# Expert lists and expert layers in one program, four row buffers, second bias by VectorE

### What does this kernel compute?

```python
h = vit_tower(x)            # 64 images, 197 tokens, D = 128, 4 layers
h = h + kernel_attention(layernorm(h))
x_flat = layernorm(h).reshape(N, 128)            # N = 64 * 197
probs = softmax(x_flat @ Wr, axis=0)             # over all rows, 8 experts
vals, idx = top_k(probs.T, 1024)                 # each expert takes its 1024 rows
hid = gelu(einsum('ecd,edf->ecf', x_flat[idx], W1) + b1[:, None, :], approximate=False)
out_e = einsum('ecf,efd->ecd', hid, W2) + b2[:, None, :]
output = zeros_like(x_flat).at[idx.reshape(-1)].add((vals[..., None] * out_e).reshape(-1, 128))
return h + output
```

### What was edited?

The two programs become one. `ffn` is gone; its tiles, semaphores and work stand behind the routing work in the same engine programs, with all 8 experts written out and no loop. GpSimd no longer makes `begun`: VectorE does, two experts ahead. GpSimd waits until the probabilities are saved to `table`, then gathers experts 0, 1 and 2, each as soon as its list is there, and from then on gathers expert e+3 before it scatters expert e; the rows have four buffers instead of two, and a scatter's first four transfers need only the first half of `y`. The transfers read `index_all` itself and not a copy. The bias `b2` is no longer a row matmul on TensorE: VectorE adds it, then multiplies by the weight. `b1` and `b2` of all experts and the weights of experts 0 and 1 are loaded at the start of the routing stage. TensorE's first `turn` waits for the seventh list, because it writes a PSUM bank that the lists use.

```diff
...
         CH4 = SL // 2
         GC = R + 1
         NG = 3
+        NX = 4
         M0 = P1 // 32 * 32
         table_rows = table.rearrange("b n w -> (b n) w")
         out_rows = out.rearrange("b n d -> (b n) d")
...
             begun = sb("begun", [128, 2, CAP], bf16)
             passed_by = sb("passed_by", [128, SL, R], bf16)
             place = sb("place", [128, SL])
+            w1 = sb("w1", [128, 2, F])
+            w2 = sb("w2", [128, 2, FC, D])
+            b1 = sb("b1", [128, E8, FC])
+            b2 = sb("b2", [128, E8, D])
+            x = sb("x_rows", [128, NX, SL, GW])
+            xT = sb("xT", [128, 2, 512])
+            hid = sb("hid_e", [128, 2, FC, 512])
+            y = sb("y_rows", [128, 2, SL, D])
             ps = pb("moe_ps", [128, 8, 512])
             dve_n, pe_n, exp_done, p_raw, pm_ready, p_saved = (sem(n) for n in (
...
             block = st.enter_context(nc.Block())
...
-            BANKS = (0, 6, 2)
+            BANKS = (0, 2, 5)
             @block.gpsimd
             def _(pool):
...
                 put(pool.tensor_copy(slot_row[:, :], slot_i32[:, :]), 8)
                 put(pool.iota(slot_i32[:, 0:SL], pattern=[[128, SL]], base=0, channel_multiplier=1), 9)
                 pool.tensor_copy(slot_of[:, :], slot_i32[:, 0:SL]).then_inc(consts_ready, 1)
+                pool.wait_ge(p_saved, 48)
+                def gather(e):
+                    if e >= NX:
+                        pool.wait_ge(y_ready, (e - NX) * 2 + 2)
+                    pool.wait_ge(idx_ready, e + 1)
+                    for i in range(SL):
+                        pool.indirect_dma_start(out=x[:, e % NX, i, :], out_offset=None, in_=table_rows,
+                                                in_offset=bass.IndirectOffsetOnAxis(ap=index_all[:, e, i:i + 1], axis=0)).then_inc(gathered[e % NX], 16)
+                def scatter(e):
+                    if e >= 1:
+                        pool.wait_ge(added, e * (SL * 16))
+                    for c in range(2):
+                        pool.wait_ge(y_ready, e * 2 + c + 1)
+                        for i in range(CH4 * c, CH4 * (c + 1)):
+                            pool.indirect_dma_start(out=out_rows, out_offset=bass.IndirectOffsetOnAxis(ap=index_all[:, e, i:i + 1], axis=0),
+                                                    in_=y[:, e % 2, i, :], in_offset=None, compute_op=ALU.add).then_inc(added, 16)
+                for e in range(NX - 1):
+                    gather(e)
                 for e in range(E8):
-                    if e == 0:
-                        pool.wait_ge(first_ready, 1)
-                    if e >= 2:
-                        pool.wait_ge(begun_used, e - 1)
-                    pool.tensor_scalar(begun[:, e % 2, :], slot_row[:, :], first[:, e:e + 1], None, ALU.is_ge).then_inc(begun_ready, 1)
+                    if e + NX - 1 < E8:
+                        gather(e + NX - 1)
+                    scatter(e)
+                pool.wait_ge(added, E8 * SL * 16)
             @block.sync
             def _(sp):
+                def load_expert(e):
+                    sp.dma_start(w1[:, e % 2, :], A["W1"][e]).then_inc(w_in[e % 2], 16)
+                    sp.dma_start(w2[:, e % 2, :, :], A["W2"][e].rearrange("(c p) d -> p c d", p=128)).then_inc(w_in[e % 2], 16)
+                sp.dma_start(b2[:, :, :], A["b2"].partition_broadcast(128)).then_inc(b_in, 16)
+                for e in range(E8):
+                    for f in range(FC):
+                        sp.dma_start(b1[:, e, f:f + 1], A["b1"][e, f * 128:(f + 1) * 128].rearrange("(p a) -> p a", a=1)).then_inc(b_in, 16)
+                load_expert(0)
+                load_expert(1)
                 sp.wait_ge(pm_ready, 1)
                 for t in range(2):
                     sp.dma_start(table[:, 1 + t * P1:1 + (t + 1) * P1, D:GW].rearrange("b p e -> p b e"),
...
                 sp.dma_start(table[:, 0:1, D:GW].rearrange("b p e -> p b e"),
                              pm[P1:R, :, :].rearrange("p (b t) e -> p b t e", t=2)[:, :, 0, :]).then_inc(p_saved, 16)
                 sp.wait_ge(p_saved, 48)
+                for e in range(2, E8):
+                    sp.wait_ge(down_ps, e * 2 - 2)
+                    load_expert(e)
             @block.scalar
             def _(act):
...
                 act.wait_ge(rise_ps, 1)
                 act.activation(rise[:, :, 0:R].rearrange("p (a e) j -> p a e j", a=2), ps[:, 4:6, 0:EH * R].rearrange("p a (e j) -> p a e j", j=R),
                                ACT.Copy).then_inc(rise_ready, 1)
+                act.wait_ge(b_in, 16 * (1 + E8 * FC))
+                for e in range(E8):
+                    for c in range(2):
+                        n = e * 2 + c
+                        act.wait_ge(xT_ps, n + 1)
+                        if n >= 2:
+                            act.wait_ge(up_ps, n * FC - FC)
+                        act.activation(xT[:, c, :], ps[:, 7 * c, :], ACT.Copy).then_inc(xT_ready, 1)
+                    for c in range(2):
+                        n = e * 2 + c
+                        if n >= 2:
+                            act.wait_ge(down_ps, n - 1)
+                        for f in range(FC):
+                            act.wait_ge(up_ps, n * FC + (f + 1))
+                            act.activation(hid[:, c, f, :], ps[:, 1 + f, :], ACT.Gelu, bias=b1[:, e, f:f + 1]).then_inc(hid_ready, 1)
             @block.tensor
             def _(pe):
...
                         last = pe.matmul(ps[:, BANKS[e % NG] + c // CH4, (c % CH4) * GC:(c % CH4 + 1) * GC],
                                          begun[:, e % 2, c * 128:(c + 1) * 128], rise[:, e, :], start=True, stop=True)
                     last.then_inc(reach_ps, 1)
-                    if e < E8 - 2:
-                        pe.wait_ge(reach_ps, e + 1)
-                        pe.sem_inc(begun_used, 1)
+                def turn(e, c):
+                    n = e * 2 + c
+                    if e == 0:
+                        pe.wait_ge(idx_ready, E8 - 1 + c)
+                    if c == 0:
+                        pe.wait_ge(gathered[e % NX], (e // NX + 1) * (SL * 16))
+                    if n >= 2:
+                        pe.wait_ge(xT_ready, n - 1)
+                    for s in range(4):
+                        last = pe.transpose(ps[:, 7 * c, s * 128:(s + 1) * 128], x[:, e % NX, 4 * c + s, 0:D], ident[:, :])
+                    last.then_inc(xT_ps, 1)
+                def up(e, c):
+                    n = e * 2 + c
+                    if c == 0:
+                        pe.wait_ge(w_in[e % 2], (e // 2 + 1) * 32)
+                    pe.wait_ge(xT_ready, n + 1)
+                    for f in range(FC):
+                        if n >= 1:
+                            pe.wait_ge(hid_ready, n * FC + (f + 1 - FC))
+                        pe.matmul(ps[:, 1 + f, :], w1[:, e % 2, f * 128:(f + 1) * 128], xT[:, c, :], start=True, stop=True).then_inc(up_ps, 1)
+                def down(e, c):
+                    n = e * 2 + c
+                    pe.wait_ge(hid_ready, n * FC + FC)
+                    if n >= 2:
+                        pe.wait_ge(summed, n - 1)
+                    for s in range(4):
+                        for f in range(FC):
+                            last = pe.matmul(ps[:, 5 + c, s * D:(s + 1) * D], hid[:, c, f, s * 128:(s + 1) * 128], w2[:, e % 2, f, :],
+                                             start=(f == 0), stop=(f == FC - 1))
+                    last.then_inc(down_ps, 1)
+                for e in range(E8):
+                    for stage in (turn, up, down):
+                        for c in range(2):
+                            stage(e, c)
             @block.vector
             def _(dve):
...
                 dve.tensor_tensor(upto[:, :, :], scan_a[:, :, :], taken_e[:, :, :], ALU.subtract).then_inc(upto_ready, 1)
                 dve.wait_ge(first_ps, 1)
                 dve.tensor_copy(first[:, :], ps[:, 3, 0:E8]).then_inc(first_ready, 1)
+                def begin(e):
+                    dve.tensor_scalar(begun[:, e % 2, :], slot_row[:, :], first[:, e:e + 1], None, ALU.is_ge).then_inc(begun_ready, 1)
+                dve.wait_ge(first_ready, 1)
+                begin(0)
+                begin(1)
                 for e in range(E8):
                     both = ps[:, BANKS[e % NG]:BANKS[e % NG] + 2, 0:CH4 * GC].rearrange("p a (c j) -> p a c j", j=GC)
                     by_bank = passed_by[:, :, :].rearrange("p (a c) j -> p a c j", a=2)
...
                         dve.wait_ge(place_ready, e)
                     dve.tensor_tensor(by_bank, both[:, :, :, 0:R], slot_of[:, :].rearrange("p (a c j) -> p a c j", a=2, j=1)
                                       .to_broadcast([128, 2, CH4, R]), ALU.is_le).then_inc(passed_ready, 1)
+                    if e + 2 < E8:
+                        begin(e + 2)
                     dve.wait_ge(passed_ready, e + 1)
                     if e >= 1:
                         dve.wait_ge(idx_ready, e)
...
```

(85 more changed lines are left out.)

### What does the profiler show before the change?

One profiled execution on the slowest core, in us unless ns is written; L12 is line 12 of the kernel. 1 busy time (PEld: TensorE's weight loads), 2 busy tenths in 40 slices (PEclk: granted clock), 3 DMA queues, 4 the chain that ended last, 5 costly groups with the idle time before them and its releaser, 6 DMA issues. The chain is left out here.

```text
span 3219.1 us, 87529 instructions
## 1 busy us (share of the span) xinstructions
PE 2881.1 (90%) x27838; PEld 2112.7 (66%) x27838; DVE 2224.1 (69%) x6057; ACT 1995.7 (62%) x3650; POOL 1552.6 (48%) x1794
## 2 busy tenths in 40 slices
PE   8779999999999999999999999999999968872785
PEld 8746666677666666866666668666666857761553
DVE  7647777778677776867777768777776868967100
ACT  6437777666677776657777656677775768840221
POOL 0245555325455552545555326455551357772577
PEclk9859999989899998989999979999997989985897
DMA  8433333302233332023333302233331001221233
GB/s 336 159 72 84 89 83 86 79 9 41 70 84 84 89 84 51 10 59 88 84 84 87 83 9 39 74 89 84 84 90 35 2 6 50 55 56 3 61 67 33
DMA packets 210643, 227.90 MB, mean 71 GB/s; under 512 B 53920, under 2 KB 196094, under 8 KB 210430
## 3 DMA queue, kind: packets, MB, share of 16 engines
q1 hardware_dynamic: 198840, 216.40, 27.4%
q0 software_dynamic: 11264, 8.66, 1.9%
q10 hardware_dynamic: 326, 0.15, 0.0%
HBM read 50.18 MB, written 17.51 MB: 21 GB/s over the span
## 5 line engine op out<-in xcount | busy, mean ns | idle before, releaser
L1035 DVE TENSOR_REDUCE negmax<-ps 99x4 f32<-99x792 f32 x1024 | 1004.9, 981 | 265.1 <-PE ps L738 256.2
L579 ACT ACTIVATE probs<-ps 99x792 f32<-99x792 f32 x1024 | 847.1, 827 | 343.7 <-PE ps L725 315.1
L725 PE MATMUL ps<-Q,K 49*99 49x198 f32 x4096 | 453.4, 301 | 63.9 <-ACT probs L579 59.6
L782 PE MATMUL ps<-probs,V 99*32 99x198 f32 (+1 forms) x8192 | 475.0, 351 | 0.0
L725 PEld LDWEIGHTS ps<-Q,K 49*99 49x99 f32 x4096 | 266.5, 167 | 231.2 <-ACT probs L579 104.7
L738 PE MATMUL ps<-K,Q 48*99 48x198 f32 x4096 | 378.9, 264 | 11.0 <-DVE negmax L1035 7.9
L478 POOL CAST hi<-xqk 128x396 fp32r<-128x396 f32 x256 | 132.7, 518 | 510.1 <-ACT xqk L558 500.6
L738 PEld LDWEIGHTS ps<-K,Q 48*99 48x99 f32 x4096 | 273.4, 168 | 25.7 <-DVE negmax L1035 14.8
L782 PEld LDWEIGHTS ps<-probs,V 99*32 99x32 f32 (+1 forms) x8192 | 221.5, 113 | 102.5 <-issue 5.8
L480 POOL TENSOR_TENSOR lo<-xqk,hi 128x396 fp32r<-128x396 f32 x256 | 268.4, 1048 | 20.5
L906 PEld LDWEIGHTS ps<-wfc,hid 128*99 128x99 f32 x2048 | 235.9, 166 | 33.1 <-issue 17.2
(11 more groups left out here) (246 smaller groups left out, 5593.9 us busy)
## 6 DMA issues: line engine op xcount, KB each, us to landing
Q<-hi SPq DMA_DIRECT2D x512, 99.0 KB, 3.4
K<-hi SPq DMA_DIRECT2D x512, 99.0 KB, 3.5
xt<-in_x SPq DMA_DIRECT2D x16, 2352.0 KB, 9.5
Q<-lo SPq DMA_DIRECT2D x256, 99.0 KB, 3.5
K<-lo SPq DMA_DIRECT2D x256, 99.0 KB, 3.5
out_dram<-h SPq DMA_DIRECT2D x64, 98.0 KB
table<-r_g SPq DMA_DIRECT2D x64, 98.0 KB
Q<-mT SPq DMA_DIRECT2D x256, 6.2 KB
```

The costliest lines, as they stand in the source:

```text
L579: act.activation(probs[:, 2 * g:2 * g + 2, :], ps[0:R, 0:2, 0:2 * W], ACT.Exp, scale=SCALE).then_inc(probs_ready, 1)
L725: last = pe.matmul(ps[0:R, o, t * W:(t + 1) * W], K[rows, b, c, im * W + t * R:im * W + (t + 1) * R], Q[rows, b, c, im * W:(im + 1) * W], ...
L782: last = pe.matmul(ps[32 * i:32 * i + 32, 4, c * W:(c + 1) * W], V[0:rows_k, b, im * 2 + tk, hd, :], probs[0:rows_k, im * HEADS + hd, tk * ...
L1035: dve.tensor_reduce(negmax[:, im, :, :, c].rearrange("p t o -> p o t"), ps[0:R, 2:4, 0:2 * W].rearrange("p o (t c) -> p o t c", t=2), AX.X ...
```

### How fast was the old version?

| | us |
|---|---|
| median of 3 runs (3208.65 to 3222.16) | 3221.7 |
| the profiled execution, its own time | 3220.84 |
| its span in the trace | 3219.1 |
| GpSimd (POOL) busy, whole span | 1552.6 |
| TensorE (PE) busy, whole span | 2881.1 |
| gathers (L2000), 64 issues, busy | 61.6 |
| scatters (L2010), 64 issues, busy | 99.6 |

### What did the forecast say?

GpSimd's issue of row transfers was taken as the bound: gathers until 3003.8 us, four pairs until 3105.4, three bare scatter sets until 3157.9, last set 20.6, giving 3178.5; predicted 3182 us, range 3169 to 3198.

### Faster or slower?

Run time went down by 1.1%.

The changed kernel took 3172.84 us (median of 4 runs, 3168.92 to 3177.3). The kernel before, run beside it, took 3215.18 us (median of 4 runs, 3196.59 to 3222.16). The ratio is 0.9889, with a 95% interval of 0.985 to 0.9928. It is faster by 42 us, or 1.1%.

What follows compares the result with a forecast made beforehand.

Steps and rivals of the forecast that it cites:

- The total: Whole kernel: 3178.5 us summed instead of 3219.1, 40.6 less; 3182 predicted, range 3169 to 3198, faster 0.95.
- What bounds: Where the change acts, GpSimd's issue of row transfers sets the end; TensorE's work per expert is shorter and lies beside it.
- The head: From `first` to the first gather: VectorE makes two `begun` of about 1.2 us each, so gathering starts 20 us earlier.
- The wait for the first expert: Before the first scatter: GpSimd's 14.7 us wait with two row buffers goes, as four gathers, 40 us, run first.
- just in time: First expert's result: first half near 3001 us, second near 3007, with gathers running until 3003.8.
- The index copies: Ahead of each transfer set on GpSimd: the copies go, about 1 us each (0.19 us, and 1.01 us idle behind one).
- off the path: Second bias moved to VectorE, and early weight loads: claimed to lie off the path; no size given.
- The end: After the paired sets: three bare scatter sets of 17.5 us, then the last set with its end as before, 20.6 us.
- The strongest other side: VectorE's wider operations and transfers slow GpSimd's 128 issues by 0.45 us each, 58 us: about 3239 us; slower 0.02.

### Why was the prediction right, and which of its steps missed?

The main cause of the 42 us (3215.18 to 3172.84, ratio 0.9889): GpSimd's queue, which sets the end of this kernel, starts its row transfers 20.75 us earlier after the search and then loses less time between them. It no longer makes `begun`, the comparison that each expert's list of rows is built from, for all eight experts ahead of its first gather; it no longer stands still for the first expert's result; and the bare semaphore increments between its transfer sets are gone. With `begun` put back on GpSimd alone, the stretch from `first`, VectorE's copy that ends the search, to the end of the span grew from 223.3 us by 14.7 us, and the median of 10 runs was 3188.91 us. With the copies of the row numbers and their increments put back alone it grew by 9.9 us, with two row buffers alone by 4.0 us. With all of these undone together, and with the old order of gathers, scatters that wait for a whole result, and the second bias on TensorE, it was 260.8 us, against 263.3 before.

Point by point:

- **The total.** 3182 us was forecast, 3169 to 3198 as range; 3172.84 was measured. Of the difference between the two profiled spans (43.6 us), 3.6 lie ahead of `first`, in a part that the change leaves alone. From the first gather to the end, 215.1 us were reckoned and 216.5 measured. That this fits within 1.4 us is in part luck, because misses cancel: the four gather sets ahead of the first scatter took 0.8 us more than reckoned, the three bare scatter sets 1.7 us less, the end 2.0 us more. A pair of one scatter set and one gather set was put at 25.4 us, 0.5 more than the 14.9 and 10.0 us that the forecast named for the two. No row was named for this 0.5, yet 25.4 is what the pairs took.
- **What bounds.** The forecast took GpSimd's issue of transfers as the bound, with TensorE beside it. That held: with the second bias back on TensorE, 64 more matmuls, the stretch did not grow. TensorE is busy 89% of the whole span, but 17.9 us of the 25.4 from the fourth scatter set to the fifth.
- **The head.** The first gather was put 7.4 us after `first`; it came after 6.8, against 27.6 before. The size of `begun` on VectorE was wrong: about 1.2 us was estimated from an operation on 792 elements that reads PSUM and takes 0.98 us (by elements that scales to 1.27), and 0.74 was measured (2.84 on GpSimd). The first six lists came 2.6 to 2.9 us apart. The Trainium skill, VectorE: DVE Perf Modes, "The perf-mode tier table (the rule you actually need)", gives 1227 ns for a `tensor_scalar` on 2048 fp32 elements in SBUF, its 2× tier. Half of it, 0.61 us, is an estimate from that page that lies nearer to the trace's 0.74.
- **The wait for the first expert.** GpSimd's 14.7 us wait for the first expert's result was forecast to vanish, with the first half of the result "just in time", 37.6 us after the first gather. It vanished, and the half was there after 32.4 us: TensorE starts behind the seventh list, which was put 20.6 us after the first gather and came after 14.4. With two row buffers put back alone, 10.5 us of wait came back, but the price at the end was only 4.0 us: 3.7 us of waits for landing, 1.6 us of scatter issue and 2.0 us behind the last set's start went at the same time. A removed wait is not a gain of its own length.
- **The index copies: the step that failed.** The forecast said that the copies of the row numbers ahead of each transfer set go, "about 1 us each". Both the cause and the size were wrong. The copies alone, put back, cost 1.4 us for 16 (some 0.18 us each in the gap, less what shorter scatter issues gave back). The bare semaphore increments that stood with them cost 8.6 us more; the idle time behind a copy was 0.28 us without and 0.88 us with them. Together that is 0.62 us per set and not 1, as 0.30 us of issue stand ahead of a set anyway. The rows showed idle time behind a copy, and the prediction gave it to the copy instead of asking what else the queue held there.
- **The second bias "off the path": it missed by 1.8 us.** TensorE's bias matmuls were off the path, but the two wide VectorE operations that replaced them were not free: with the bias back on TensorE the stretch shrank to 221.5 us. A scatter issue that began just behind VectorE's multiplication took 2.06 us instead of 1.56.
- **The end.** Three bare scatter sets (sets with no gathers between them) were forecast at 17.5 us each; 16.6, 17.1 and 17.1 were measured. The forecast took them from a distance of 17.4 us in the kernel before, which still had an index copy and its increments in it. The last set with its end was taken as before, 20.6 us, and took 22.7. From the end of the last transfer's issue to the end of the span it was 8.1 us in all five kernels with four row buffers and 6.1 in all three with two, so the 2.0 us go with the buffers; why, no run shows.
- **The strongest other side.** The forecast's main counter-case was that VectorE and the transfers slow each of GpSimd's 128 issues by 0.45 us, 58 us in all; it named no row for the 0.45. The effect exists, and single scatter issues lost 0.5 us, but only those that met certain VectorE operations. On average it is 0.02 us per gather (962 ns before, 984 changed) and 0.03 per scatter (1557 and 1590), about 3.5 us over 128 issues.

### What carries over to other kernels?

When one engine's queue sets the end, list everything that the queue holds between its long operations, the bare semaphore increments too, and start it on the first piece of input that is ready; the work that feeds it belongs on another engine. More buffers ahead of a queue bring the wait that they fill less the landing waits that they move to the end, so count both. Where the part ahead of the change differs between executions by 20 us, compare traces from a mark behind that part.

### What did the runs show of the hardware that was not expected?

- A bare semaphore increment in GpSimd's queue between a copy and the next indirect transfer is dear: the idle time grew from 0.28 to 0.88 us with a pair of increments around the copy. The increment itself took 0.02 us, and 0.80 us lay between it and the transfer. The copy of 128x8 numbers costs 0.20 us, and 0.28 us behind it take the place of 0.30 us of issue.
- Some of VectorE's operations lengthen a transfer issue of GpSimd that starts while they run, and the lengthening is what is left of the operation at that moment, less some 0.13 us. Beside `begun`, a `tensor_scalar` from SBUF to SBUF with 0.27 us left, a gather issue took 1.09 us instead of 0.94. Beside the product of two SBUF tiles, a gather issue that met it with 0.34 us left took 1.15, and a scatter issue that met it with 0.63 us left took 2.06 instead of 1.56. An issue that started earlier than the product was not lengthened (1.56 us). Nor were issues beside operations with one input in PSUM: 0.94 us with 0.86 us left of the comparison `passed_by`, 0.95 with 0.65 left of the addition of the bias. The Trainium skill, SBUF — State Buffer, "Who interferes with whom", says that VectorE has one pair of ports in common with GpSimd, that an operation with two SBUF inputs contends there with GpSimd's reads, and that a `tensor_scalar` in its two-port mode takes the pair for the whole instruction, so that the one that comes second is fully blocked. The trace agrees with a full block from some 0.13 us into the issue on: the later the issue met the operation, the less it lost.
- The granted clock of the whole span was 0.923 to 0.935 in these executions, and `first` came at 2961.6 us at the lowest and 2943.7 us at the highest, by code that is the same up to there. The mean clock alone does not order them: the earliest `first`, 2939.7 us, came at 0.930.
